# One wait per product on TensorE for the first tile of a group

### What is the reference?

```python
def attn(x, d, mix_v, mix_r, Wv, Wr, Wo):          # x is the layer-normed input, 8 x 2048 x 512
    prev = scan(new = xt + state * d, gives the old state)       # along the 2048 tokens
    v_in = x * mix_v + prev * (1.0 - mix_v)
    r_in = x * mix_r + prev * (1.0 - mix_r)
    return sigmoid(r_in @ Wr.T) * ((v_in @ Wv.T) @ Wo.T)

def ffn(x, rhs):                                   # both sides rounded to int8 by absmax scales
    return int32_product(q(x), q(rhs)) * lhs_scale * rhs_scale

xn = layernorm(x)
out = x + attn(xn) * silu(ffn(xn))
```

### Which lines change?

In the first tile of a group (`j == 0`) each product waited, ahead of each of its four chunks, for that chunk's upper half and for its lower half: eight waits. Now it waits once, ahead of its first matmul, until the lower half of the group's last chunk is there. A lower half is computed from its upper half, and the halves come in chunk order, so this one count covers the others. Matmuls, their order and the other waits are the same.

```diff
-            def fp32_product(bank, hi, lo, w_hi, w_lo, g, j, hi_done, lo_done, group_end, out=slice(0, H)):
+            def fp32_product(bank, hi, lo, w_hi, w_lo, g, j, lo_done, group_end, out=slice(0, H)):
                 cols = slice(j * P, (j + 1) * P)
+                if j == 0:
+                    wait(pe, lo_done, group_end)
                 for c in range(HC):
-                    if j == 0:
-                        wait(pe, hi_done, group_end - HC + c + 1)
-                        wait(pe, lo_done, group_end - HC + c + 1)
                     pe.matmul(bank[:, out], hi[:, g, c, cols], w_hi[:, c, out], start=(c == 0), stop=False)
                     pe.matmul(bank[:, out], hi[:, g, c, cols], w_lo[:, c, out], start=False, stop=False)
                     last = pe.matmul(bank[:, out], lo[:, g, c, cols], w_hi[:, c, out], start=False, stop=(c == HC - 1))
```

More of the change, by code:

```diff
@@ L455, in slot @@
                     wait(pe, sr_done, u + 1)
-                    fp32_product(R_ps, r_hi, r_lo, wr_hi, wr_lo, g, j, r_hi_done, r_lo_done, group_end).then_inc(R_done, 1)
+                    fp32_product(R_ps, r_hi, r_lo, wr_hi, wr_lo, g, j, r_lo_done, group_end).then_inc(R_done, 1)
                     if isinstance(u, int) and u == -1:
@@ L461, in slot @@
                         for h in range(2):
-                            fp32_product(last_banks[h], v_hi, v_lo, wvo_hi, wvo_lo, g, j, v_hi_done, v_lo_done, group_end,
+                            fp32_product(last_banks[h], v_hi, v_lo, wvo_hi, wvo_lo, g, j, v_lo_done, group_end,
                                          slice(h * HALF, (h + 1) * HALF)).then_inc(VO_half, 1)
                     else:
-                        fp32_product(VO_ps, v_hi, v_lo, wvo_hi, wvo_lo, g, j, v_hi_done, v_lo_done, group_end).then_inc(VO_done, 1)
+                        fp32_product(VO_ps, v_hi, v_lo, wvo_hi, wvo_lo, g, j, v_lo_done, group_end).then_inc(VO_done, 1)
                 if live(u, 1) and not closing(u):
```

### What did one profiled run look like?

One profiled execution on the slowest core, in us unless ns is written; L12 is line 12 of the kernel. 1 busy time (PEld: TensorE's weight loads), 2 busy tenths in 40 slices (PEclk: granted clock), 3 DMA queues, 4 the chain that ended last, 5 costly groups with the idle time before them and its releaser, 6 DMA issues.

```text
span 831.8 us, 14504 instructions
## 1 busy us (share of the span) xinstructions
PE 808.6 (97%) x3709; PEld 366.2 (44%) x3709; DVE 779.2 (94%) x1258; ACT 779.0 (94%) x1360; POOL 760.6 (91%) x900
## 2 busy tenths in 40 slices
PE   3999999999999999999999999999999999999998
PEld 3544444444444444444444444444444444444444
DVE  7989999999999999999999999999999999999973
ACT  6989999999999999999999999999999999999862
POOL 2669999999999999999999999999999999999885
PEclk9999999999999999999999999999999999999999
DMA  9247877877777777767777777777777777776421
GB/s 323 70 116 187 177 198 191 188 194 194 196 189 194 196 189 195 197 184 198 200 194 190 189 202 186 199 197 192 191 191 201 188 196 194 188 191 159 127 72 56
DMA packets 252802, 151.34 MB, mean 182 GB/s; under 512 B 202460, under 2 KB 202728, under 8 KB 252776
## 3 DMA queue, kind: packets, MB, share of 16 engines
q1 hardware_dynamic: 252752, 151.05, 68.5%
q10 hardware_dynamic: 24, 0.01, 0.0%
HBM read 37.75 MB, written 65.01 MB: 124 GB/s over the span
## 4 chain that ended last, share of the span: by engine, by line
POOL 54%; DMA 15%; issue 14%; PE 10%; ACT 5%; SPq 1%; DVE 1%; POOLq 1%; ACTq 0%; DVEq 0%
POOL gate L981 14%; POOL gate L985 12%; POOL r_lo L935 11%; DMA xT<-split_rows 8%; DMA split_rows<-halves 6%; POOL x_sb L996 6%; POOL halves L975 4%; POOL rstd L957 4%; ACT gate L573 1%; PE R_ps L427 1%; PE R_ps L429 1%; PE R_ps L428 1%; PE VO_ps L429 1%; PE F_ps L441 1%; PE VO_ps L428 1%
## 5 line engine op out<-in xcount | busy, mean ns | idle before, releaser
L427 PE MATMUL R_ps<-wr_hi,r_hi 128*128 128x512 f16 x512 | 194.0, 379 | 5.4 <-ACT gate L577 2.4
L429 PE MATMUL R_ps<-wr_hi,r_lo 128*128 128x512 f16 x512 | 194.0, 379 | 0.0
L428 PE MATMUL R_ps<-wr_lo,r_hi 128*128 128x512 f16 x512 | 194.0, 379 | 0.0
L427 PE MATMUL VO_ps<-wvo_hi,v_hi 128*128 128x512 f16 x512 | 193.6, 378 | 0.3 <-DVE gate L816 0.2
L428 PE MATMUL VO_ps<-wvo_lo,v_hi 128*128 128x512 f16 x512 | 193.6, 378 | 0.0
L429 PE MATMUL VO_ps<-wvo_hi,v_lo 128*128 128x512 f16 x512 | 193.6, 378 | 0.0
L985 POOL TENSOR_TENSOR gate<-gate 128x512 f32<-128x512 f32 x127 | 162.0, 1276 | 18.2
L981 POOL TENSOR_TENSOR gate<-gate 128x512 f32<-128x512 f32 x127 | 161.9, 1275 | 16.9 <-ACT gate L573 15.9
L996 POOL TENSOR_TENSOR x_sb<-x_sb,gate 128x512 f32<-128x512 f32 x127 | 162.0, 1275 | 0.3
L736 DVE TENSOR_TENSOR_SCAN state<-XT,state,xT 128x512 f32<-128x512 f32 x120 | 153.4, 1279 | 6.1 <-ACT W L521 5.6
L935 POOL TENSOR_TENSOR r_lo<-r,r_hi 128x512 f16<-128x512 f32 x128 | 148.7, 1161 | 9.8 <-ACT r_hi L526 9.8
(11 more groups left out here) (130 smaller groups left out, 1241.3 us busy)
## 6 DMA issues: line engine op xcount, KB each, us to landing
x_sb<-in_L_attn_x_dram SPq DMA_DIRECT2D x128, 256.0 KB, 2.8
out_dram<-x_sb SPq DMA_DIRECT2D x127, 256.0 KB, 2.5
split_rows<-halves SPq DMA_DIRECT2D x120, 256.0 KB, 2.2
yT<-y SPq DMA_TRANSPOSE x128, 2.4
xT<-split_rows SPq DMA_TRANSPOSE x120, 3.3
gate<-in_L_attn_Wo_dram SPq DMA_DIRECT2D x1, 1024.0 KB, 8.1
state<-in_L_attn_Wv_dram SPq DMA_DIRECT2D x1, 1024.0 KB, 10.6
gate<-in_L_attn_Wr_dram SPq DMA_DIRECT2D x1, 1024.0 KB, 12.7
```

The source lines that it names most:

```text
L427: pe.matmul(bank[:, out], hi[:, g, c, cols], w_hi[:, c, out], start=(c == 0), stop=False)
L428: pe.matmul(bank[:, out], hi[:, g, c, cols], w_lo[:, c, out], start=False, stop=False)
L429: last = pe.matmul(bank[:, out], lo[:, g, c, cols], w_hi[:, c, out], start=False, stop=(c == HC - 1))
```

### How fast was the old version?

| what | value |
|---|---|
| time, median of 3 | 834.19 us (832.62 to 834.58) |
| profiled execution: its time, its span | 833.85 us, 831.8 us |
| PE busy (3709 matmuls) | 808.6 us, 97% |
| DVE busy | 779.2 us, 94% |
| ACT busy | 779.0 us, 94% |
| POOL busy | 760.6 us, 91% |
| granted TensorE clock | 0.998 |
| chain that ended last: POOL, DMA, issue, PE | 54%, 15%, 14%, 10% |

### What was expected?

Four engines in lockstep mid-run, GpSimd's loop at 24.28 us a group against TensorE's 24.2, and TensorE alone setting the end in the tail: 834.2 + 2.0 (lag) + 1.0 (second term) = 837.2 us, range 834.6 to 840.5.

### What happened to the run time?

About level: a run takes 0.33% more time than it did.

The changed kernel took 836.88 us (median of 20 executions, 834.77 to 838.71) against 834.31 us for the kernel before (20 executions, 831.67 to 836.9). The ratio is 1.0033, with a 95% interval of 1.0024 to 1.0043: slower by 2.6 us by the medians, and by 2.8 us by the ratio.

What follows compares the result with a forecast made beforehand.

Steps and rivals of the forecast that it cites:

- a head start that was taken away once: First tile of a group: TensorE loses its 1.9 us start ahead of GpSimd, product starts some 2.0 us later.
- the lag is paid once and not in each group: Mid-run groups: TensorE's 24.2 us fit in GpSimd's 24.28 us, so 2.0 us reaches the time once, through the tail.
- the dropped waits free nothing: TensorE at a group's first tile: the waits left out save no time in themselves.
- the product with Wr is the one that matters: Group's first tile: only the wait for r's lower half was counted, 2.0 us; the V product got no term.
- The way to the other side: TensorE at tile starts: no late sigmoids, small stalls go, others don't notice the lag; 834.0 us (within 0.3%: chance 0.42).
- The second term: Mid-run return path over VectorE, sigmoid, GpSimd: slack of 1.7 us used up, up to 0.05 us in 31 groups plus jitter, 1.0 us.

### Why was the prediction right, and where it missed?

**The main cause is a head start that was taken away once.** The kernel before let TensorE begin a group's first tile 1.9 to 2.1 us before GpSimd had finished r's last lower half, since it waited for that half only ahead of the fourth chunk, nine matmuls (1.94 us) later. With one wait at the front TensorE starts 0.05 us after that half. The lag reaches the end of the kernel because TensorE alone sets the pace there: from the last lower half of group 29 to the end of the span it was 74.4 us before and 76.3 us with the change. The front wait in the last three groups alone cost 2.2 us (ratio 1.0026, 1.0010 to 1.0041) of a change worth 2.6 us (1.0033, 1.0024 to 1.0043), with a single wait of 1.94 us on TensorE between 700 and 800 us of its trace and the same 76.3 us behind group 29.

**That the lag is paid once and not in each group** held. Between groups 5 and 29 the 24 groups took 586.06 us before and 586.27 us after. TensorE falls behind at the first group at which it had a head start: from the start of group 0 to that of group 1 it was 28.0 us before and 29.8 us after. The front wait in all groups but the last three cost 3.9 us and in the last three alone 2.2 us; each part costs about what the whole does or more. TensorE needs 24.17 us for a group's 112 matmuls and GpSimd sets 24.3 to 24.7, so a lag shrinks by a few tenths of a microsecond in a group at most, and the next front wait restores it. The trace has a matmul start every 0.216 us where TensorE waits for nothing, so 24.17 us is the pace of the engine itself here. The Trainium skill ("TensorE: Matmul & The Clock Gate", Back-to-back issue gap) gives N / 2.4 + 2.5 for an isolated matmul at the full clock, 215.8 ns for 512 columns, and about 131 ns for a stream of weight loads and matmuls; the trace agrees with the first in a stream too, and not with the second.

**That the dropped waits free nothing** held: without the four waits for upper halves, and nothing else changed, the ratio was 1.0005 (0.9996 to 1.0014). That the product with Wr is the one that matters, which the sum took for granted, held too: the front wait in the product with Wv and Wo alone gave 0.9996 (0.9982 to 1.0010), in the product with Wr alone 1.0054 (1.0039 to 1.0069).

**The way to the other side**, that the removal of small stalls pays for the lag, fell. Waits of TensorE's weight loads for a late sigmoid went from 4.8 us to 0.3 us between 60 and 790 us, as it assumed, but the 24 groups mid-run became no shorter.

**The second term came near in size by luck; its place was wrong.** The prediction added 1.0 us because the lag uses up VectorE's slack of 1.7 us, and a return path over the int8 product, VectorE, the sigmoid and GpSimd takes as long as a group. The slack is gone, as said (VectorE starts 0.03 us after the int8 product). But the path isn't yet the longest: the 24 groups mid-run took 0.2 us more, less than the same stretch differs between executions, and not up to 0.05 us in each. How near it is was shown by holding TensorE back 0.6 us more: that cost 11.6 us over the changed kernel, 0.5 us in each group.

**What fills that term instead** lies in the first 150 us, and is seen in records but wasn't isolated. The profiled execution of the changed kernel shows the granted clock at half, 1.2 instead of 2.4 GHz, for 3.4 us; that begins 1.1 us after TensorE had stood idle for 2.2 us:

```profile
121.60:123.80 2.20, 0.07 (x1) 0.00 (x0) 2.09 (x6) 2.20 (x5) 2.20 (x3) 1.00 0.73 184
123.80:128.80 5.00, 4.94 (x16) 1.92 (x17) 4.56 (x8) 3.42 (x7) 4.29 (x5) 0.66 0.74 180
...
124.95:128.30 3.35, 3.35 (x9) 1.21 (x8) 3.26 (x6) 1.77 (x4) 3.14 (x3) 0.50 0.67 200
```

These are three stretches of its busy times by engine; the third column from the right is the granted clock, and PE gets 16 matmuls done in the 5.0 us of the second. That tile took 7.74 us in place of 6.05. From the start of group 1 to that of group 5 the changed kernel took 102.6 us, against 100.2 us before, and 98.6 and 100.9 us with only the four waits for upper halves left out and with the front wait in the product with Wv and Wo alone; with the front wait in all groups but the last three, and the clock at full throughout, the same stretch took 100.7 us. A mean clock of 0.996 or less over the whole execution was found in 10 of 20 executions of the changed kernel and in 5 of the 40 executions of the kernel before that ran beside the experiments. In the changed kernel those ten took 837.3 us on average and the six at 0.998 or more 835.7; in the kernel before it was 834.7 us for the five and 833.9 us for thirty. The other executions, at 0.997, took 837.2 us (four) and 833.1 us (five). So about 1.9 us of the loss is the lag, and the remaining 0.7 us goes with the clock in the first groups, which falls more often where the front wait is. This division isn't shown by an experiment of its own. Nor does a fall need the front wait: in the profiled execution with the front wait in the last three groups alone the clock fell at 103.7 us, among groups that waited chunk by chunk, and the same stretch of groups 1 to 4 took 102.0 us, so the head start didn't absorb it. And the clock doesn't explain why the front wait in the product with Wr alone took 838.6 us; that stays open.

### What carries over to other kernels?

A wait belongs right before the first instruction that needs the data. Merging waits moves the early ones forward, and what they lose is the head start, here nine matmuls; count what lies between the old and the new place before counting the waits saved.

In a pipeline of engines with nearly equal periods such a move isn't paid in each turn but once, where the tail hangs on the engine that was held back. It also spends the slack of the engines behind it, and past that slack the price changes from once to each turn: 2.6 us for the first 1.94 us of lag, 11.6 us for the next 0.6 us. The Trainium skill ("Perfetto Trace Analysis", Optimization Strategies) says to optimize the engines that block the critical path when TensorE stands idle for them. The trace agrees in so far as GpSimd is what TensorE waits for here. But the 20.9 us of waiting in the list of waits aren't the price of the change: the 24 groups mid-run took as long before, 586.06 against 586.27 us, with the idle time under other names. What TensorE loses to GpSimd's pace is 24.42 - 24.17 = 0.25 us in a group, before as well as after, and the change adds only its lag of 1.94 us to that.

### What did the runs show of the hardware?

The granted clock fell to half, for 3.4 us, 0.5 to 1.1 us after TensorE had stood idle for 2.2 to 2.3 us: in the changed kernel, with the front wait in the product with Wr alone, with it in the last three groups alone (there at 103.7 us, where a late sigmoid had held up TensorE), and with TensorE held back 0.6 us more. The fall isn't certain. With the front wait in all groups but the last three TensorE stood idle just as long, and the clock stayed full to the end:

```profile
120.57 0.39 PE L430 MATMUL R_ps<-wr_hi,r_hi 128*128 128x512 f16 x1 [2.21 <-POOL r_lo L938]
```

Idle times of 1.01 to 1.94 us, behind the first 40 us of the eight traces, were followed by no fall.

A matmul that waits starts soon after its releaser: r's lower half ended at 418.96 and the matmul began at 419.01, 0.05 us later; at group 29 it was 0.14 us (760.34 to 760.48). Waits that are already met cost nothing measurable on TensorE: with four fewer in each of the two products of a group's first tile, 256 in all, the ratio was 1.0005 (0.9996 to 1.0014).
